# Front stage of a time-mixing layer: two mix banks, a bank shared by two column tiles, later decays, and low-rank values stored by 64 rows

## The diff under test

The mix gets two PSUM banks in turn, and TensorE's mix n waits for the product of n − 2 and no longer of n − 1. The bank for that comes from letting the last two fifths of z and the first decay product share one bank, in partitions 0 to 63 and 64 to 127. ScalarE takes the exponentials of a block one slot later and ahead of the tanh of z, and SyncE stores them one slot later. The scratch tensor for z is laid out anew: in place of three parts of 32 rows for each of five streams it holds one plane of high and one of low values, 128 rows each, so that a window is written by four stores of 64 rows where there were six of 2 x 32, two in each of the two slots after the local copies. The streams gather their three parts of 32 rows by three loads where there was one of 96.

```diff
--- before.py
+++ after.py
@@ -99,7 +99,8 @@
         Z_LAG, MIX_LAG = 2, 13
         D_LAG = MIX_LAG + 2
         RATE_LAG = D_LAG + CB + 1
-        SLOTS = NB + RATE_LAG
+        ACT_LAG = RATE_LAG + 1
+        SLOTS = NB + ACT_LAG
 
         ident = sb("ident", [P, P])
         maa, maaw, bias = (sb(n, [P, CB]) for n in ("maa", "maaw", "bias"))
@@ -124,9 +125,10 @@
         rate = sb("rate", [P, 2, WIN])
         stage = sb("stage", [P, 4, WIN])
         ps_t = [ps(f"pst{n}", [P, WIN]) for n in range(2)]
-        ps_za, ps_zb = ps("psza", [3 * DMIX, WIN]), ps("pszb", [2 * DMIX, WIN])
-        ps_mix = ps("psmix", [P, WIN])
-        ps_d = ps("psd", [2 * DDEC, WIN])
+        ps_za = ps("psza", [3 * DMIX, WIN])
+        ps_mix = [ps(f"psmix{n}", [P, WIN]) for n in range(2)]
+        ps_side = ps("psside", [2 * DDEC, WIN])
+        ps_zb, ps_d = ps_side[:DDEC, :], ps_side[DDEC:, :]
         ps_out = [ps(f"pso{n}", [P, WIN]) for n in range(2)]
 
         consts, turner, zeroed, zero_stored, w2_ready = sem("consts"), sem("turner"), sem("zeroed"), sem("zero_stored"), sem("w2_ready")
@@ -195,20 +197,23 @@
                 sp.dma_start(hT[:, b, w * WIN + 1:w * WIN + 1 + WIN], h[:, w % 2, b, 1:WIN + 1]
                              ).then_inc(h_stored[w % 2], 16)
 
-            def store_z(w):
+            def place_z(w):
+
+                sp.wait_ge(z_high, 2 * w + 1)
+                sp.wait_ge(z_low, 2 * w + 1)
+
+                after(sp, mixed, CB * (w - 1))
+                for part, a in enumerate((za_hi, za_lo, za_hi)):
+                    sp.dma_start(zw[part * DMIX:(part + 1) * DMIX, w % 2, :].bitcast(F32),
+                                 a[:DMIX, :].bitcast(F32)).then_inc(zw_loaded[w % 2], 16)
+
+            def store_z(w, which):
 
                 cols = slice(w * WIN, w * WIN + WIN)
-                sp.wait_ge(z_high, 2 * (w + 1))
-                sp.wait_ge(z_low, 2 * (w + 1))
-
-                after(sp, mixed, CB * (w - 1))
-                parts = [(slice(part * DMIX, part * DMIX + DMIX), a, bb)
-                         for part, (a, bb) in enumerate(((za_hi, zb_hi), (za_lo, zb_lo), (za_hi, zb_hi)))]
-                for rows, a, bb in parts:
-                    sp.dma_start(zw[rows, w % 2, :].bitcast(F32), a[:DMIX, :].bitcast(F32)).then_inc(zw_loaded[w % 2], 16)
-                for rows, a, bb in parts:
-                    sp.dma_start(zs[1:3, rows, cols], a[DMIX:, :].bitcast(F32)).then_inc(z_stored, 16)
-                    sp.dma_start(zs[3:5, rows, cols], bb[:].bitcast(F32)).then_inc(z_stored, 16)
+                sp.wait_ge((z_high, z_low)[which], 2 * (w + 1))
+                a, bb = ((za_hi, zb_hi), (za_lo, zb_lo))[which]
+                sp.dma_start(zs[which, 0:2 * DMIX, cols], a[DMIX:, :].bitcast(F32)).then_inc(z_stored, 16)
+                sp.dma_start(zs[which, 2 * DMIX:, cols], bb[:].bitcast(F32)).then_inc(z_stored, 16)
 
             def store_decay(n):
                 w, b = of(n)
@@ -222,13 +227,15 @@
                 if has(n):
                     store_h(n)
                 if b == Z_LAG and 0 < w <= NW:
-                    store_z(w - 1)
-                if has(n - RATE_LAG):
-                    store_decay(n - RATE_LAG)
+                    place_z(w - 1)
+                if Z_LAG < b <= Z_LAG + 2 and 0 < w <= NW:
+                    store_z(w - 1, b - Z_LAG - 1)
+                if has(n - ACT_LAG):
+                    store_decay(n - ACT_LAG)
             sp.wait_ge(zero_stored, 16)
             for s in h_stored:
                 sp.wait_ge(s, 16 * NB // 2)
-            sp.wait_ge(z_stored, 16 * 6 * NW)
+            sp.wait_ge(z_stored, 16 * 4 * NW)
             for s in stored:
                 sp.wait_ge(s, 16 * NB // 4)
 
@@ -294,7 +301,7 @@
                 for n, (low, full, high) in enumerate(((za_lo, za, za_hi), (zb_lo, zb, zb_hi))):
                     dve.wait_ge(z_high, 2 * w + n + 1)
 
-                    after(dve, z_stored, 16 * 6 * w)
+                    after(dve, z_stored, 16 * 4 * w)
                     after(dve, zw_loaded[(w - 1) % 2], 16 * 3 * ((w + 1) // 2))
                     dve.tensor_tensor(low[:], full[:], high[:].bitcast(F32), ALU.subtract).then_inc(z_low, 1)
 
@@ -303,7 +310,7 @@
                 dve.wait_ge(mixed, n + 1)
 
                 after(dve, xf_ready, n - 1)
-                dve.scalar_tensor_tensor(prod[:, n % 2, :], ps_mix[:], maaw[:, b:b + 1], xx[:, w % 2, b, :],
+                dve.scalar_tensor_tensor(prod[:, n % 2, :], ps_mix[n % 2][:], maaw[:, b:b + 1], xx[:, w % 2, b, :],
                                          ALU.add, ALU.mult).then_inc(prod_ready, 1)
                 dve.wait_ge(prod_ready, n + 1)
 
@@ -367,8 +374,8 @@
 
                 after(act, z_low, 2 * w)
                 act.activation(za[:], ps_za[:], ACT.Tanh).then_inc(z_tanh, 1)
-                act.activation(zb[:], ps_zb[:], ACT.Tanh).then_inc(z_tanh, 1)
-                after(act, z_stored, 16 * 6 * w)
+                act.activation(zb[:], ps_zb, ACT.Tanh).then_inc(z_tanh, 1)
+                after(act, z_stored, 16 * 4 * w)
                 after(act, zw_loaded[(w - 1) % 2], 16 * 3 * ((w + 1) // 2))
                 for n, (hi, full) in enumerate(((za_hi, za), (zb_hi, zb))):
                     act.wait_ge(z_tanh, 2 * w + n + 1)
@@ -379,7 +386,7 @@
 
                 after(act, out_done, CB * (w - 1))
                 for part in range(2):
-                    act.activation(td[part * DDEC:(part + 1) * DDEC, w % 2, :], ps_d[DDEC:, :], ACT.Tanh
+                    act.activation(td[part * DDEC:(part + 1) * DDEC, w % 2, :], ps_d, ACT.Tanh
                                    ).then_inc(td_ready, 1)
 
             def decay(n):
@@ -403,10 +410,10 @@
                 w, b = of(n)
                 if has(n):
                     copy_h(n)
+                if has(n - ACT_LAG):
+                    decay(n - ACT_LAG)
                 if b == Z_LAG - 1 and 0 < w <= NW:
                     finish_z(w - 1)
-                if has(n - RATE_LAG):
-                    decay(n - RATE_LAG)
                 if has(n - D_LAG) and (n - D_LAG) % CB == CB - 1:
                     bend((n - D_LAG) // CB)
                 for t in range(1, NW):
@@ -440,7 +447,7 @@
 
             def low_rank_rest(n):
                 w, b = of(n)
-                pe.matmul(ps_zb[:], w1s[:, b, 3 * DMIX:], xxx[:, n % 4, :], start=b == 0,
+                pe.matmul(ps_zb, w1s[:, b, 3 * DMIX:], xxx[:, n % 4, :], start=b == 0,
                           stop=b == CB - 1).then_inc(z_done, 1)
 
             def mix(n):
@@ -449,8 +456,8 @@
                     pe.wait_ge(w2_ready, 2)
                 if b == 0:
                     pe.wait_ge(zw_loaded[w % 2], 16 * 3 * (w // 2 + 1))
-                after(pe, prod_ready, n)
-                pe.matmul(ps_mix[:], w2[:, b * P:(b + 1) * P], zw[:, w % 2, :], start=True,
+                after(pe, prod_ready, n - 1)
+                pe.matmul(ps_mix[n % 2][:], w2[:, b * P:(b + 1) * P], zw[:, w % 2, :], start=True,
                           stop=True).then_inc(mixed, 1)
 
             def wait_decay_in(n):
@@ -461,7 +468,7 @@
 
             def decay_in(n):
                 w, b = of(n)
-                pe.matmul(ps_d[DDEC:, :], dw1[:, b, :], xf[:, n % 4, :], start=b == 0,
+                pe.matmul(ps_d, dw1[:, b, :], xf[:, n % 4, :], start=b == 0,
                           stop=b == CB - 1).then_inc(d_done, 1)
 
             def decay_out(n):
@@ -620,8 +627,10 @@
                                  w2_dram[streams[s][1]]).then_inc(w2_loaded, 16)
 
             def load_z(s, local, parity):
-                sp.dma_start(z[:, parity].bitcast(F32),
-                             zs[streams[s][1], :, bass.ds(local * WIN, WIN)]).then_inc(z_loaded[parity], 16)
+                rows = slice((streams[s][1] - 1) * DMIX, streams[s][1] * DMIX)
+                for part, which in enumerate((0, 1, 0)):
+                    sp.dma_start(z[part * DMIX:(part + 1) * DMIX, parity].bitcast(F32),
+                                 zs[which, rows, bass.ds(local * WIN, WIN)]).then_inc(z_loaded[parity], 16)
 
             def load_h(local, b):
                 sp.dma_start(h[:, b, :], hT[:, b, bass.ds(local * WIN, WIN + 1)]).then_inc(h_loaded[b], 16)
@@ -859,7 +868,7 @@
             def mix(w, pair, parity, s, b):
                 if b == 0:
                     pe.wait_ge(w2_ready, 2 * (s + 1))
-                    pe.wait_ge(z_loaded[parity], 16 * (pair + 1))
+                    pe.wait_ge(z_loaded[parity], 3 * 16 * (pair + 1))
 
                 wait_back(pe, prod_ready, w, b, 2)
                 pe.matmul(ps_mix[b % 2][:], w2[:, s % 2, b * P:(b + 1) * P], z[:, parity],
@@ -1849,7 +1858,7 @@
         return nc.dram_tensor(name, shape, F32, kind="Internal").ap()
 
     blocks = lambda ap: ap.rearrange("(b p) n -> p b n", p=P)
-    hT, zs = blocks(scratch("hT", [C, T + 1])), scratch("zs", [NMIX, 3 * DMIX, T])
```

(1 more changed line is left out.)

## The computation

```python
def _L0_attn_ref(hidden, ...):
    shifted = jnp.pad(hidden, ((0, 0), (1, 0), (0, 0)))[:, :-1]
    xx = shifted - hidden
    xxx = hidden + xx * time_maa_x
    z = jnp.tanh(jnp.einsum('btc,cd->btd', xxx, time_maa_w1)).reshape(Bq, Tq, 5, DMIX)
    mix = jnp.einsum('btfd,fdc->fbtc', z, time_maa_w2)
    mw, mk, mv, mr, mg = (mix[0], mix[1], mix[2], mix[3], mix[4])
    xw = hidden + xx * (time_maa_w + mw)
...
    xg = hidden + xx * (time_maa_g + mg)
    r = jnp.einsum('btc,ac->bta', xr, W_r)
...
    dd = jnp.einsum('btd,da->bta', jnp.tanh(jnp.einsum('btc,cd->btd', xw, time_decay_w1)), time_decay_w2) + time_decay
    w = jnp.exp(-jnp.exp(dd))
...
    def step(S, inputs):
        r_t, k_t, v_t, w_t = inputs
        kv = k_t[..., :, None] * v_t[..., None, :]
        out_t = jnp.einsum('bhn,bhnm->bhm', r_t, u[None, :, :, None] * kv + S)
        S = kv + w_t[..., :, None] * S
        return (S, out_t)
...
x = x + _L0_attn_ref(_layernorm(x, axis=-1), ...)
x = x + _L0_ffn_ref(_layernorm(x, axis=-1), L0_ffn_factors, L0_ffn_bias)
return x
```

## Where the time went without the edit

| | us |
|---|---|
| median of 3 runs | 3385.93 (3383.04 to 3386.58) |
| the profiled execution | 3388.12, its span 3386.3 |
| TensorE busy over the span | 3063.4 (90%) |
| VectorE, ScalarE, GpSimd busy | 1886.4 (56%), 1242.0 (37%), 971.7 (29%) |
| front stage: its last exponential ends at | 394.9 |
| TensorE, VectorE, ScalarE busy from 217 to 257 | 31.4, 26.7, 20.9 of 40 |
| the same from 337 to 397 | 30.4, 11.4, 27.8 of 60 |

### Profiler output for the unedited kernel

One profiled execution on the slowest core, in us unless ns is written; L12 is line 12 of the kernel. 1 busy time (PEld: TensorE's weight loads), 2 busy tenths in 40 slices (PEclk: granted clock), 3 DMA queues, 4 the chain that ended last, 5 costly groups with the idle time before them and its releaser, 6 DMA issues. The chain is left out here.

```text
span 3386.3 us, 61374 instructions
## 1 busy us (share of the span) xinstructions
PE 3063.4 (90%) x22368; PEld 2364.8 (70%) x22368; DVE 1886.4 (56%) x2578; ACT 1242.0 (37%) x2109; POOL 971.7 (29%) x685
## 2 busy tenths in 40 slices
PE   5777479999999999996999947999999999869999
PEld 2222168888888888884888846877777777758887
DVE  6765254556445654445554257777777777443332
ACT  3555322223222322212222136666666666322221
POOL 1110133444434344332443222323232233011111
PEclk9888689999999999997999967999999999979999
DMA  6443453335334533343333143444444444232221
GB/s 207 168 143 118 136 165 120 120 123 177 124 119 126 174 125 122 119 126 105 122 121 119 57 118 115 136 127 132 123 130 126 133 131 130 73 125 87 87 87 68
DMA packets 332534, 420.26 MB, mean 124 GB/s; under 512 B 32320, under 2 KB 197696, under 8 KB 332320
## 3 DMA queue, kind: packets, MB, share of 16 engines
q1 hardware_dynamic: 332320, 417.13, 38.9%
HBM read 270.77 MB, written 144.71 MB: 123 GB/s over the span
## 5 line engine op out<-in xcount | busy, mean ns | idle before, releaser
L722 POOL TENSOR_TENSOR p_xx<-p_h 128x512 f32<-128x512 f32 x256 | 392.0, 1532 | 1031.9 <-DVE p_prod L774 877.6
L883 PE MATMUL p_out<-p_hi,p_whi 128*128 128x512 f32 x1536 | 604.3, 393 | 5.3 <-DVE p_wlo L761 5.3
L883 PE MATMUL p_out<-p_lo,p_whi 128*128 128x512 f32 x1536 | 605.0, 394 | 0.0
L883 PE MATMUL p_out<-p_hi,p_wlo 128*128 128x512 f32 x1536 | 604.1, 393 | 0.0
L774 DVE SCALAR_TENSOR_TENSOR p_prod<-p_mix,p_maa,p_xx 128x512 f32<-128x512 f32 x256 | 192.0, 750 | 632.4 <-issue 466.7
L835 ACT ACTIVATE p_stage<-p_out 128x512 f32<-128x512 f32 x256 | 153.1, 598 | 782.3 <-PE p_out L883 782.3
L1314 ACT COPY r_rbd<-r_rb 64x512 f32<-64x512 f32 x448 | 282.8, 631 | 327.0 <-DVE r_rb L1175 303.1
L1126 POOL TENSOR_TENSOR r_kb<-r_kb,r_decays 128x512 f32<-128x512 f32 x192 | 226.5, 1180 | 563.2 <-PE r_a L1476 468.8
L766 DVE TENSOR_TENSOR p_lo<-p_xf,p_hi 128x512 fp32r<-128x512 f32 x256 | 364.7, 1433 | 0.2
L883 PEld LDWEIGHTS p_out<-p_hi,p_whi 128*128 128x128 f32 x1536 | 291.7, 190 | 69.3 <-issue 5.8
L883 PEld LDWEIGHTS p_out<-p_hi,p_wlo 128*128 128x128 f32 x1536 | 291.5, 190 | 64.8
(11 more groups left out here) (135 smaller groups left out, 5047.2 us busy)
## 6 DMA issues: line engine op xcount, KB each, us to landing
p_h<-hT SPq DMA_DIRECT2D x256, 256.5 KB, 3.0
p_factor<-in_factors SPq DMA_DIRECT2D x128, 256.0 KB, 2.9
n_x<-in_hidden SPq DMA_DIRECT2D x32, 512.0 KB, 6.4
hT<-n_h SPq DMA_DIRECT2D x64, 256.0 KB, 4.2
wT<-n_stage SPq DMA_DIRECT2D x64, 256.0 KB, 2.6
kT<-p_stage SPq DMA_DIRECT2D x64, 256.0 KB, 2.1
rT<-p_stage SPq DMA_DIRECT2D x64, 256.0 KB, 2.1
gT<-p_stage SPq DMA_DIRECT2D x64, 256.0 KB, 2.1
```

The costliest lines, as they stand in the source:

```text
L722: pool.tensor_tensor(xx[:, b % 2, :], h[:, b, 0:WIN], h[:, b, 1:WIN + 1], ALU.subtract).then_inc(xx_ready.sem, 1)
L883: mm = pe.matmul(ps_out[n % 4][:], left, right, start=b == 0 and xs is hi and ws is w_hi, stop=b == CB - 1 and xs is lo)
```

## Expected

The prediction took a ring of waits, with no engine full, to bound the front stage. It summed 3386 − 38 (seven windows) − 12 (stores of z) = 3336 and took 3340 us, range 3316 to 3370.

## On the chip

Run time went down by 2.5%.

The change made the kernel faster: 3297.74 us (3296.21 to 3301.3, four runs) against 3384.48 us for the kernel before on the same chip; the ratio is 0.9749, 95% interval 0.9732 to 0.9766.

The account below looks back on a forecast made before the run.

Parts of the forecast that it names:

- the window after the change: Front stage, first 396 us: a window of 512 tokens falls from 39.0 to about 33.5 us, 38 us over seven windows.
- the slow stores of z: End of the front, 337 to 346 us: DMA at 24 to 51 GB/s holds ScalarE 13.0 us; new stores save about 12.
- a ring of waits: Front stage: TensorE's mix waits for VectorE's product, VectorE for h from ScalarE, ScalarE for the decay product; no engine is full.
- a reserve: Whole kernel: 3340 us taken instead of the summed 3336, as some opened waits move to the z and tanh chains.
- two of the waits: Front windows: two mix banks remove TensorE's wait for the product (47.2 us), later decays ScalarE's for the decay product (76.5 us).
- VectorE's own work: Each front window: at most 24 us for eight slots of four operations, an estimated 30 with statistics and low parts of z.
- the turns round the tanh of z and of the decays: Once a window each in the front, remaining beside VectorE's 30 us in the expected 33.5 us; no separate size stated.
- The strongest counter-case: Front: column products serialise on the shared bank, 1.2 us in each of 64 slots, 77 us, ending near 3400; slower 0.06.
- The small terms: Three loads of z for one cost under 1 us at the next stage's start; decays a slot later add nothing visible.
- the extra slot: End of the front: decays a slot later add nothing visible, as the tail is ScalarE's exponentials one after the other.

## Review

### Why the prediction was wrong: the window after the change was put at 33.5 us, and the slow stores of z were counted once

**The main cause.** The change took 86.7 us (3384.48 to 3297.74) by two things that need each other: it opened a ring of waits between TensorE, ScalarE and VectorE, and it ended slow stores of z that would have held the windows anew. With the old storing of z put back alone (six stores of 2 x 32 rows, all in one slot) the kernel took 3353.7 us, 56 us more than with the whole change; with the new storing alone it took 3365.7, only 19 us less than before. So the banks and the later decays alone bring 31 us, the storing alone 19, and both together 87.

**Where the sum missed.** The forecast gain was 46 us, the measured one 86.7. Of the 41 us between them, 28 lie in the seven windows of 512 tokens (66.1 us went there, 38 were forecast) and 7 behind the last window (19.0, 12 were forecast); 4 were taken off the sum as a reserve that was not needed, and 1.5 went ahead of the first window.

**What bounds the front: right.** The prediction saw that no engine was full and that a ring of three waits set a window of 39.0 us. Between 60 and 260 us the waits fell from 62.5 to 2.4 us (ScalarE for the decay product), from 46.4 to 12.1 (TensorE's mix for VectorE's product) and from 55.2 to 17.7 (VectorE for h).

**Which waits had to go: only half right.** The prediction removed two of the waits and did not ask whether one would do. Each is enough: with the decays back in their old slot the kernel took 3301.0 us, with one mix bank and the two products that share a bank in banks of their own 3300.8, with both parts 3297.7, and the ranges of these runs overlap. In the first of these ScalarE still waited 25.4 us for the decay product between 60 and 260 us, in the second TensorE's mix 33.7 for VectorE's product; their windows were 29.1 and 29.9 us. So the long waits of the kernel before (62.5 and 46.4 us) were not two losses to be removed one by one, but one loss seen from two engines.

**The window after the change: this step failed.** The prediction expected 33.5 us: an estimated 30 us of VectorE's own work, and 3.5 for the turns round the tanh of z and of the decays. Measured were 29.6 us, less than the work alone had been put at. The term that was mis-sized is VectorE's work: it was busy 26.1 us of each window after the change, and the trace of the kernel before already showed 26.3 of 39.0. The rest of a window is 3.5 us, as much as the allowance for the turns, but by luck: in the window that starts at 206.1 us VectorE waited for h five times, 0.4 to 1.1 us each, never behind the tanh of z and once behind the tanh of the decays. That VectorE's work is what bounds the window now is argued, not shown, as TensorE is as busy (134 of 150 us for both). Where TensorE had the full clock (four stores of z, all in one slot) the window was 29.1 us.

**The slow stores: counted once, and they would have come in every window.** The prediction read their crawl rightly, 24 to 55 GB/s behind the last window, and that a decay store queued behind them held ScalarE for 13.0 us. But it counted that once, about 12 us at the end, where the long wait showed. The same stores went out in every window, and the closed ring hid them: ending them with the ring closed shortened the window only from 39.0 to 38.4 us. With the ring open and the old storing, windows took 34.7 us instead of 29.6: 5.1 us in each of seven, 36 us, and the stretch behind the last window took 15 us more (123.8 us from the last cast of z to the next stage's first copy, against 109.1). These are some 50 of the 52 us between the two profiled executions; the medians lie 56 apart. So the banks and the later decays alone brought 31 us where the prediction gave them 38, and the storing on top of them brought 56 where it gave 12. That 34.7 lies near the forecast 33.5 is chance: the forecast had no term for the stores in a window. With the whole change the end of the front fell by 19.0 us (63.8 to 44.8 us from the last cast of z to the last exponential), where 12 were forecast; the new storing alone gave 15.4 of them.

**Why the stores crawled: the shape, shown.** Six stores of 64 rows with the same 768 KB, all in one slot, took 3298.7 us, no more than the change itself. Four stores of 2 x 32 rows took 3308.1 us in two slots and 3317.8 in one. So neither the bytes nor the count nor the burst is the cause by itself; a destination of 2 x 32 rows is, and the bytes in one piece say how much it costs. The Trainium skill, "DMA: Bandwidth & Descriptors", section "Why a DMA increments its semaphore by 16 and not by 1", says that a transfer runs on the largest number of DMA engines, up to 16, that divides the slowest dimension of both its access patterns: by that, an estimate of 2 of 16 for 2 x 32 rows and all 16 for 64. The traces agree: the DMA share stood at a tenth and the rate near 50 GB/s while such stores drained, against mostly 200 to 360 GB/s behind the stores of 64 rows. No trace here shows single engines.

**Why it costs so abruptly: in part argued.** Decay stores issued behind the crawling stores of z landed up to 13.9 us after their issue, and up to 8.8 in the kernel with the whole change. The decays have four stage buffers, one filled per slot of 29.6 / 8 = 3.7 us, so about 15 us of slack by estimate. At 50 GB/s, 256 KB take 5 us, 512 KB 10 us and 768 KB 16 us, and behind them come the h and decay stores that piled up. The cost of these three was 10, 20 and 56 us. The traces add that SyncE itself was held while it issued: the next decay store took up to 5.2 us to issue behind 768 KB of slow stores and up to 2.1 behind 512 KB, where 0.33 is the median, and everything after it in the queue started as much later. That the cost rises where the crawl comes near the slack fits this, but the number of stage buffers was not varied.

**The strongest counter-case did not come.** It had the two column products serialise on the shared bank and the kernel end near 3400 us. They start 10 ns apart and take 0.64 us each, as long as before. The price of the case was also too high: one behind the other, two products of 0.64 us take 0.64 us more, not 1.2, which is 41 us over 64 slots and not 77. The Trainium skill, "PSUM — Partial Sum Buffer", section "PSUM bank collisions raise a hardware error", has it that different column tiles may write the same bank at the same time if their partitions are disjoint; the trace agrees.

**The small terms: right.** From the last exponential to the next stage's first copy, where the three loads of z in place of one fall, it took 0.6 us more with the change (1.4 with the new storing alone), where under 1 was said; no cost of the extra slot can be seen.

### What to carry to other kernels

Waits that stand in a ring can be one loss seen several times: find the ring, try to open it at the cheapest place, and read the new bound from the busiest engine's own work. That work stands in the trace of the kernel before: 26.3 us a window there, 26.1 after, where the estimate was 30. A slow transfer that shows one long wait at the end of a stage may run in every period behind a slower ring; when a change opens that ring, count the transfer once per period against the slack of its buffers. Look at the outer dimension of a store: the same 768 KB in a burst cost nothing as 64 rows and 56 us as 2 x 32.

### What the runs showed of the hardware

Stores of 2 x 32 rows of 2 KB moved at some 20 to 60 GB/s with the DMA a tenth busy; stores of 64 such rows left no such stretch. Stores of other data issued behind such 2 x 32 stores landed up to 13.9 us after their issue (2.0 us at best), and the issue itself took SyncE up to 5.2 us (0.33 us in the median). TensorE's granted clock in the front rose from 0.85 to 0.94 (100 to 250 us) as its idle time fell from 36 to 16 us, with the same products. This speed was worth little by then: the kernel with its four stores of z in one slot had 1.00 there, and its windows were 29.1 us against 29.6.
